# Attention vector times W on TensorE in the prologue of a graph attention layer, with fewer unread turns

## The diff under test

TensorE turns the four 128x128 blocks of W and a 4x128 tile of the attention vector, ScalarE copies both out of PSUM, eight matmuls of two columns give the two extra columns of W, and ScalarE copies them into W. This takes the place of four multiply-and-add passes on VectorE. The unread turns are 16 and 14 instead of 44 and 12; group 0's product with W is split in the middle; the dot products of the bias move from behind the centring of group 3 to ahead of the statistics of group 3; the squares of W move on ScalarE behind group 0's stores; the loads of x no longer wait for the second half of group 0; the broadcast vector is loaded behind the small one.

```diff
-WARM_FIRST, WARM_SECOND = 44, 12
+WARM_FIRST, WARM_SECOND = 16, 14
...
+        wa_rows = sb("wa_rows", [2 * KH, P])
+        wa_cols = sb("wa_cols", [P, 2 * KH])
...
-        w_prod, w_sq = w_work[:, 0:2], w_work[:, 2]
+        w_prod, w_sq, w_t = w_work[:, 0:2], w_work[:, 2], w_work[:, 3]
...
+        w_turned_acc, w_columns = acc[:, 0].rearrange("p (h k c) -> p h k c", h=KH, k=KH), acc[:, 1, 0:2 * KH].rearrange("p (k j) -> p k j", k=KH)
+        wa_turned_acc = acc[:, 2, 0:2 * KH]
...
             sp.dma_start(g_ext[:, 0:DC, 0:D], x_groups[0][:, 0:DC]).then_inc(x_first_in, 16)
-            sp.wait_ge(x_in[0], 16)
             for g in range(1, NG):
...
             idle_turns(spare, WARM_FIRST)
+            pe.wait_ge(weights_in, 48)
+            for h in range(KH):
+                for k in range(KH):
+                    nc.tensor.transpose(w_turned_acc[:, h, k], w_ext[:, k, h * P:(h + 1) * P], ident[:])
+            nc.tensor.transpose(wa_turned_acc, wa_rows[:], ident[0:2 * KH, 0:2 * KH]).then_inc(w_turned_psum, 1)
+            pe.wait_ge(w_turned, 2)
+            for k in range(KH):
+                for h in range(KH):
+                    mm = nc.tensor.matmul(w_columns[:, k], w_t[:, h, k * P:(k + 1) * P], wa_cols[:, h::KH], start=(h == 0), stop=(h == KH - 1))
+            mm.then_inc(w_columns_psum, 1)
             turn_by_tile(0, 0)
             idle_turns(spare, WARM_SECOND)
             pe.wait_ge(w_ready, 1)
 
-            for g, before in ((0, GT - 1), (1, GT // 2)):
+            for g, before in ((0, GT // 2), (1, GT // 2)):
...
-            act.dma_start(wa_b[:], w_att.partition_broadcast(P)).then_inc(weights_in, 16)
+            wa_halves = w_att.rearrange("(j h p) -> j h p", h=KH, p=P)
+            for j in range(2):
+                act.dma_start(wa_rows[KH * j:KH * (j + 1)], wa_halves[1 - j]).then_inc(weights_in, 16)
+            act.dma_start(wa_b[:], w_att.partition_broadcast(P)).then_inc(biases_in, 16)
...
             deviation(0)
+            act.wait_ge(w_turned_psum, 1)
+            nc.scalar.activation(wa_cols[:], wa_turned_acc, ACT.Copy).then_inc(w_turned, 1)
+            nc.scalar.activation(w_t.rearrange("p h c -> p (h c)"), acc[:, 0], ACT.Copy).then_inc(w_turned, 1)
             for n in range(DC, GT):
                 centre(0, 0, n)
-            turned_y(0, 0)
-            act.wait_ge(weights_in, 32)
-            nc.scalar.activation(w_sq, w_ext[:, :, 0:D], ACT.Square).then_inc(w_sq_ready, 1)
+            act.wait_ge(w_columns_psum, 1)
+            nc.scalar.activation(w_ext[:, :, D:NE], w_columns, ACT.Copy).then_inc(w_ready, 1)
+            turned_half(0, 0, 0)
             deviation(1)
-            stored_g(0, 0)
+            turned_half(0, 0, 1)
             for n in range(DC, GT):
                 centre(1, 1, n)
+            stored_g(0, 0)
             turned_half(1, 1, 0)
             deviation(2)
             turned_half(1, 1, 1)
             stored_g(0, 1)
+            act.wait_ge(weights_in, 48)
+            nc.scalar.activation(w_sq, w_ext[:, :, 0:D], ACT.Square).then_inc(w_sq_ready, 1)
...
-            def weights():
-                dve.wait_ge(weights_in, 32)
...
             def shift():
 
-                dve.wait_ge(w_ready, 1)
-                dve.wait_ge(biases_in, 32)
+                dve.wait_ge(biases_in, 48)
...
             centre(0)
-            weights()
             group_statistics(1)
             newton_all(1)
             centre(1)
             group_statistics(2)
+            shift()
             done = 0
             for g in range(2, NG):
...
                 centre(g)
-                if g == 3:
-                    shift()
```

More of the change, by code:

```diff
@@ L190, in build @@
         units = sem("units")
+        w_turned_psum = sem("w_turned_psum")
+        w_turned = sem("w_turned")
+        w_columns_psum = sem("w_columns_psum")
         w_ready = sem("w_ready")
```

## The program it belongs to

```python
def ref(X, A, W_fc, b_fc, w_att, b_att):        # X: layernorm(x) then relu, 8192x256
    H = X @ W_fc + b_fc                         # 256 -> 256
    s_src = H @ w_att[:d]
    s_dst = H @ w_att[d:]
    scores = s_src[:, None] + s_dst[None, :] + b_att
    scores = jnp.where(A > 0, scores, jnp.float32(NEG_INF))   # A: 8192x8192 int32
    alpha = jax.nn.softmax(scores, axis=1)
    return alpha @ H
h = jnp.maximum(_layernorm(x, axis=-1), 0.0)
x = x + ref(h, adj, ...)
```

## The kernel as it stood

| | |
|---|---|
| time, median of 3 runs | 989.39 us (989.03 to 989.62) |
| the profiled execution | 989.91 us, span 988.2 us |
| TensorE busy | 981.1 us (99%) |
| VectorE, ScalarE, GpSimd busy | 760.7, 87.4, 139.5 us |
| W: DMA issued, landed | at 1.41 us, 4.2 us later |
| the broadcast attention vector: issued, landed | at 1.95 us, 4.3 us later |
| unread turns, 6 to 7 us and 7 to 8 us | 6 and 11 instructions in the slice |
| TensorE's wait for group 3's centring (before 23.26 us) | 0.6 us |
| DMA from 11.55 to 23.26 us | about 360 GB/s |

### Its profile

The page is one execution under the profiler, slowest core; times in us unless marked ns, Lnnn a source line. Parts: engine busy times, 40 slices in busy tenths (PEclk is TensorE's granted clock), DMA queues, the critical chain, the costliest instruction groups (busy, mean ns, idle before and its releaser), DMA issues.

```text
span 988.2 us, 22430 instructions
## 1 busy us (share of the span) xinstructions
PE 981.1 (99%) x8648; PEld 873.8 (88%) x8648; DVE 760.7 (77%) x1431; ACT 87.4 (9%) x216; POOL 139.5 (14%) x262
## 2 busy tenths in 40 slices
PE   8999999999999999999999999999999999999998
PEld 7887888888888888888888888888888888888887
DVE  7999999997778777877787778777877778777611
ACT  5888500000000000000000000000000000000000
POOL 0310012111110111111111111111101110100000
PEclk9999999999999999999999999999999999999999
DMA  9999499999888888898889888988898889860000
GB/s 306 200 213 218 81 220 221 220 215 206 161 163 181 169 162 163 175 176 161 161 171 182 161 162 167 185 159 162 163 187 162 162 163 182 169 124 15 21 11 12
DMA packets 64487, 160.35 MB, mean 162 GB/s; under 512 B 6608, under 2 KB 31568, under 8 KB 64464
## 3 DMA queue, kind: packets, MB, share of 16 engines
q0 software_dynamic: 36864, 134.23, 71.1%
q1 hardware_dynamic: 26624, 24.91, 8.4%
q10 hardware_dynamic: 976, 0.92, 0.3%
HBM read 285.87 MB, written 8.39 MB: 298 GB/s over the span
## 4 chain that ended last, share of the span: by engine, by line
PE 99%; ACT 1%; issue 0%; DVE 0%; POOL 0%; ACTq 0%; DVEq 0%; POOLq 0%
PE acc L446 46%; PE low_acc L443 45%; PE acc L388 5%; PE low_acc L368 1%; PE low_acc L395 1%; PE low_acc L379 0%; ACT y_t L547 0%; ACT late L541 0%; ACT g_mem L555 0%; DVE late L854 0%; DVE g_mem L826 0%; DVE max_row L814 0%; ACT std L536 0%; ACT e L617 0%; PE low_acc L430 0%
## 5 line engine op out<-in xcount | busy, mean ns | idle before, releaser
L446 PE MATMUL acc<-g_mem,turned 128*128 128x258 f16 x4096 | 480.4, 273 | 0.5 <-DVE g_mem L826 0.5
L443 PE MATMUL low_acc<-g_mem,turned 128*128 128x256 f16 x4096 | 477.1, 273 | 0.0
L446 PEld LDWEIGHTS acc<-g_mem,turned 128*128 128x128 fp8e4 x4096 | 400.7, 98 | 50.5 <-issue 0.5
L443 PEld LDWEIGHTS low_acc<-g_mem,turned 128*128 128x128 fp8e4 x4096 | 400.8, 98 | 46.5
L757 DVE TENSOR_SCALAR mask<-raw 128x2048 fp8e4<-128x2048 bf16 x256 | 294.2, 1211 | 0.0
L762 DVE STREAM_TRANSPOSE turned<-mask 128x512 int32<-128x512 int32 x256 | 245.6, 1016 | 0.0
L261 POOL DMA_DIRECT2D raw<-adj x256 | 138.8, 544 | 730.2 <-DVE mask L757 659.2
L854 DVE SCALAR_TENSOR_TENSOR late<-low_acc,rden,late 128x256 f32<-128x256 f32 x64 | 31.0, 484 | 184.4 <-PE low_acc L443 183.8
L388 PE MATMUL acc<-w_ext,y_t 128*128 128x258 f32 x256 | 58.8, 381 | 0.6 <-ACT y_t L547 0.6
L388 PEld LDWEIGHTS acc<-w_ext,y_t 128*128 128x128 f32 x256 | 47.2, 190 | 7.5 <-ACT y_t L547 1.0
L849 DVE SCALAR_TENSOR_TENSOR late<-acc,rden,late 128x256 f32<-128x256 f32 x64 | 31.0, 484 | 2.2
(11 more groups left out here) (75 smaller groups left out, 136.0 us busy)
## 6 DMA issues: line engine op xcount, KB each, us to landing
raw<-adj POOLq DMA_DIRECT2D x256, 512.0 KB, 9.1
late<-x SPq DMA_DIRECT2D x64, 128.0 KB, 7.6
out<-late SPq DMA_DIRECT2D x64, 128.0 KB, 6.9
g_mem<-x SPq DMA_DIRECT2D x15, 512.0 KB, 8.7
g_mem<-x ACTq DMA_DIRECT2D x1, 256.0 KB, 4.0
g_mem<-x SPq DMA_DIRECT2D x1, 256.0 KB, 3.7
w_ext<-L_gnn_W_fc ACTq DMA_DIRECT2D x1, 256.0 KB, 4.2
wa_b<-L_gnn_w_att ACTq DMA_DIRECT2D x1, 256.0 KB, 4.3
```

What stands on the lines that cost most here:

```text
L443: return nc.tensor.matmul(low_acc[:, bank, 0:D], turned_tile(slot, t), low[:, t], start=(t == 0), stop=(t == NT - 1))
L446: return nc.tensor.matmul(acc[:, bank, 0:D + 2], turned_tile(slot, t), high_e[:, t], start=(t == 0), stop=(t == NT - 1))
```

## A guess before measuring

The prediction took TensorE's gapless stretch from 23.26 us as fixed, so only its earlier start, set in the first 24 us, counts. Start's loss and VectorE's gain sum to minus 0.8 us: 988.6 us, range 987.2 to 990.3.

## Timing with the edit

About level: a run takes 0.43% more time than it did.

The changed kernel takes 993.35 us (median of 6 runs, 992.89 to 994.02) against 989.34 us before: ratio 1.0043, 95% interval 1.0032 to 1.0054. The profiled execution took 994.02 us, its span is 992.4 us. Three of the six executions show a mean granted clock of 0.997 (992.89 to 993.26 us) and three, the profiled one among them, 1.000 (993.43 to 994.02 us), so the course of TensorE's clock differs from one execution to the next.

What follows compares the result with a forecast made beforehand.

Steps and rivals of the forecast that it cites:

- the fewer turns gain nothing by themselves: TensorE's start: removing 28 of 44 unread turns, 4.9 us of a 7.68 us block, brings no gain by itself.
- the start of W times y of group 0: TensorE's prologue: behind the added serial chain, this product begins at 12 to 13 us, not at 11.55 us.
- strongest counter-case: TensorE keeps its early slow pace into groups 0 and 1; 32 W records cost 3 us more; 991.5 us; slower 0.07.
- 0.15 us and 0.09 us for a turn: TensorE's early pace: turns of 0.15 us until 7 us, 0.09 us after.
- The DMA term: Load of W ahead of the new chain: lands at 6.5 to 7 us, about 5.6 us before, x groups issued without wait.
- VectorE's gain: VectorE drops four products with W, 1.4 us, so statistics of group 1 and later groups start 1.4 us sooner.
- The predicted regain: Group 3's centring and TensorE's gapless stretch come forward by 0.3 to 1.3 us after the start's loss.

## Review

### Why the prediction was wrong

**The main cause.** In the profiled execution TensorE stayed at its slow pace until 17.74 us instead of 7.14. With 28 of the 44 first unread turns taken out, it had nothing to do from 5.34 us until W and the attention tile had landed at about 7.9 us. The pieces behind that gap then ran slowly: a turn of group 0 took 421 ns instead of 272. These pieces are the new chain (turns of W, ScalarE's copies, tiny matmuls), the turns of group 0 and the second block of unread turns. With 16 more unread turns in that gap and nothing else altered, the changed kernel took 990.06 us instead of 993.35, and the stretch in which TensorE works without a gap began at 23.32 us instead of 27.38 (23.26 before the change). So the pace carries 3.3 of the 4.0 us by the medians (3.1 by the two ratios, 1.0043 and 1.0012).

**The size of the loss, in the trace.** W times y of group 0 began at 16.67 us, at 12.96 with the gap filled. The 3.71 us between are 0.56 us up to the tiny matmuls, 0.81 us in the tiny matmuls, 0.88 us in group 0's turns and 1.46 us in the second block of unread turns.

**Which step failed.** The prediction said that "the fewer turns gain nothing by themselves". That is true, but the sum took it for zero where it is a loss. Setting 16 and 14 turns in the kernel before, with nothing else, made it 990.68 us against 989.18. The unread turns were priced as removed work, when they were what brought TensorE to full pace or kept it there. The rest of that step was sized about right: it put the start of W times y of group 0 at 12 to 13 us, and with the gap filled that was 12.96 us; at the slow pace it was 16.67 us. The prediction named a lasting slow pace as its strongest counter-case, with 991.5 us, but gave it too small a chance (0.07 for slower) and too small a size. It looked for the loss in the 32 records of W matmuls; only the first three were slow (592 to 639 ns instead of about 380), and most of the loss lay in the new chain and in the second block of unread turns, which stand ahead of them. The rows at hand gave a warning: before the change the turns changed pace at about 7 us, and 16 turns end ahead of that, at 5.3 us. The prediction's 0.15 us and 0.09 us for a turn misled on size: they come from counting rows in slices of one microsecond, in which a row can fall into two slices; starts lie 0.21 to 0.22 and 0.11 us apart. Nor is the 7 us a fixed point: with the changed kernel's 16 turns the clock rose at 4.50 us where the loads of x waited again and at 5.36 us without the second block, but it fell again in both, at 7.91 and 8.78 us.

**The DMA term.** The landing of W, with which the new chain starts, was put at 6.5 to 7 us; the chain started at 7.95 us, when W and the small attention tile were both there. Taking out the wait ahead of the loads of x set them against these two: from the last issue to the landing of both it took 5.32 us, and 3.44 us with the wait put back, when the whole kernel took 991.28 us. That is 2.1 us less, not to be added to the 3.3 us, since an earlier landing also shortens the gap. The Trainium skill says under "Queues, rings and completion order" of "DMA: Bandwidth & Descriptors" that an engine takes turns between the queue rows that have work for it; the trace agrees in that the loads on ScalarE's queue slowed (5.32 us against 3.44) when SyncE's queue filled up.

**VectorE's gain did not arrive.** The prediction expected the gain from VectorE, which no longer computes the two columns of W. Group 1's statistics did begin 1.4 us sooner (8.24 us instead of 9.69), as predicted, and that came to nothing: the next step of VectorE stood still for 4.43 us. After the change its timeline reads (start us, us, what, and in brackets the idle time before it with what ended it):

```profile
9.68 0.30 DVE L688 BATCH_NORM_AGGREGATE mean_var<-stats 128x2 f32<-128x6 f32 x2
14.41 0.18 DVE L695 RECIPROCAL rstd<-std 128x4 f32<-128x4 f32 x1 [4.43 <-ACT std L555]
```

That standard deviation stands on ScalarE behind the copy of group 0's turns, so group 1 hangs on TensorE as well. The prediction did not price this order. With the gap filled the same wait is 2.12 us, and before the change it was 0.70 us.

**What the rest of the change is worth.** With the gap filled, W times y begins 1.41 us later than before and group 3 at the same time (23.32 and 23.26 us): the later, denser prologue gives back 1.35 us. The predicted regain (0.3 to 1.3 us "after the start's loss") was meant as net; net it is nil. The median with the gap filled is 0.9 us above the kernel before (ratio 1.0012, 1.0003 to 1.0022), while the two profiled executions differ by 0.07 us. What that remainder is stays open: the smaller moves of the change (the split of group 0's product, the bias dot products, the squares of W) were not tried alone.

**The pace and the clock.** With the loads of x waiting again, the profile caught the lower level: from 8 to 14 us the granted clock is 0.50 (1.2 GHz of 2.4), and the turns of group 0 in that stretch take 421 ns. With the second block of unread turns taken out too, the kernel took 994.46 us, no less than with it, and eight matmuls by W took 3.78 us instead of 2.33, with the clock at 0.50 until past 18 us. The Trainium skill says in "TensorE: Matmul & The Clock Gate", under "What's actually happening", that the slow state is the default and that activity releases it; the runs agree.

### What to carry to other kernels

Work on TensorE whose result is unread is not idle work: before cutting it, read from the durations in the rows at what pace the instructions behind it run, and when they reached full pace. If a chain behind a load is to replace it, fill the wait for the load; here that cost nothing on the chain and took off 3.3 us. Check it over several executions, since the clock does not take the same course in each. And when a wait ahead of bulk loads is removed, look at which load of another queue the start hangs on.

### What the runs showed of the hardware

- The granted clock of the views reads 1.00 ahead of the first change on record, whatever the pace: the changed kernel's turns take 421 ns at 1.00, and the same rows take 421 ns at 0.50 where a fall of the clock was caught. Durations are the safer reading ahead of the first rise.
- When the clock rises differs from profile to profile. With the same 16 turns from 1.66 to about 5.3 us at the start it rose at 4.50 us (loads of x waiting again), at 5.36 us (no second block), at 13.48 us (fewer turns in the kernel before) and at 17.74 us (the changed kernel).
- The clock need not fall at the idle time itself. Without the second block of unread turns, the turns of W behind 2.66 us of idleness took 272 ns, though the engine had run its 16 turns at the slow pace. The clock fell to 0.50 as they ended, at 8.78 us, and stayed there past 18 us, with TensorE at work again. The rows of the turns of W, and the windows:

```profile
L407 PE MATMUL acc<-ident,w_ext x4: 272/273/331, 8.0 to 8.4; 128*128 128x128 f32 x4
```

```profile
7.95:10.00 2.05, 1.25 (x7) 0.70 0.83 228
10.00:12.00 2.00, 2.00 (x11) 0.50 1.05 352
```

- W (256 KB) and two pieces of 1 KB behind it on ScalarE's queue had landed 5.32 us after the last issue beside the bulk loads of SyncE's queue, and 3.44 us after it without them. They count on one semaphore, so the profile does not tell which of them came last.
